# Attention with a mixture of experts: VectorE's first step reordered, and the transposes of W for heads 9 to 16 moved amid the values products

## The diff under test

On VectorE the copy of ident_r goes to the very front. Behind the maxima of head 0, the key of head 1 and the low part of the projection of head 3 now come ahead of the direct queries, and the low part of head 2's projection comes inside step 0, in the place of W group 3. TensorE projects head 2 ahead of the third and fourth maxima product of head 0, and head 3 ahead of the shift. The transposes of W groups 2 and 3 go from ahead of step 0 into the values products of steps 1 and 2, their high and low parts to the front of steps 2 and 3 on ScalarE and VectorE. SyncE lays out the high queries of heads 2 and 3 once their high part is there, then the keys, then the low queries. The waits on the reordered counters are set to match. No work is added or removed.

```diff
                     quad = end
 
 
+        WEIGHTS_IN = {(0, 1): 2, (0, 2): 3}
+        WEIGHTS_BEHIND = {(0, 2): 2, (0, 3): 3}
         TOKENS_IN = {(1, 1): 1, (1, 2): 2, (1, 3): 3}
         TOKENS_BEHIND = {(1, 2): 1, (1, 3): 2, (2, 0): 3}
         LOGITS_IN = {(1, 1): 0, (1, 2): 1, (1, 3): 2, (2, 0): 3}
 ...
 
 
             queries, keys = Step(0, 2), Step(0, 3)
-            sp.wait_ge(lo_ok, 1)
+            sp.wait_ge(hi_ok, 1)
             for s, half in ((queries, 0), (keys, 1)):
                 lay_out_queries(s, half, queries)
-                lay_out_low_queries(s, half, queries)
-            sp.wait_ge(lo_ok, 2)
+            sp.wait_ge(lo_ok, 1)
             for s, half in ((queries, 0), (keys, 1)):
                 lay_out_keys(s, half, keys)
                 lay_out_keys_again(s, half, keys)
+            sp.wait_ge(lo_ok, 2)
+            for s, half in ((queries, 0), (keys, 1)):
+                lay_out_low_queries(s, half, queries)
 
             def one_but_last(quad, k, batch):
                 if not (isinstance(quad, int) and (quad, k) == (EXPERTS_AT - 1, 3)):
 ...
             direct_queries(1, 3)
             direct_keys(1, 4)
             project_high(Step(0, 2))
+            project_high(Step(0, 3))
+            copy_shift(Step(0, 0))
             high_rows(0)
-            copy_shift(Step(0, 0))
-            project_high(Step(0, 3))
-            w_high(2)
-            w_high(3)
 
             def beside(quad, k):
 
 ...
 
             def ahead(quad, k):
 
+                if isinstance(quad, int) and (quad, k) in WEIGHTS_BEHIND:
+                    w_high(WEIGHTS_BEHIND[quad, k])
                 if isinstance(quad, int) and (quad, k) in TOKENS_BEHIND:
                     high_tokens(TOKENS_BEHIND[quad, k])
 
 ...
                 dve.tensor_tensor(lo_made[s.par][:, :], proj_bank(s)[:, :], hi_made[s.par][:, :].bitcast(fp32),
                                   ALU.subtract).then_inc(lo_ok, 1)
 
+            dve.wait_ge(const_ok, 1)
+            dve.tensor_copy(ident_r[:, :], ident[:, :]).then_inc(const_ok, 1)
             link(statistics(0))
             moments(0, NT)
             link(scales(0, 0, NT))
 ...
             w_low(0)
             direct_keys(0, 1)
             w_low(1)
-            direct_queries(0, 3)
-            dve.wait_ge(const_ok, 1)
-            dve.tensor_copy(ident_r[:, :], ident[:, :]).then_inc(const_ok, 1)
             maxima(Step(0, 0), range(NT))
             copy_shift(Step(0, 0))
+            direct_keys(1, 5)
+            project_low(Step(0, 3))
+            direct_queries(0, 3)
             direct_queries(1, 4)
-            project_low(Step(0, 2))
-            project_low(Step(0, 3))
-            direct_keys(1, 5)
-            w_low(2)
 
             def over_e(ap):
                 return ap.unsqueeze(2).to_broadcast([P, TILES, E])
 
             def ahead_of_maxima(quad, k):
+                if (quad, k) in WEIGHTS_BEHIND:
+                    w_low(WEIGHTS_BEHIND[quad, k])
                 if (quad, k) in TOKENS_BEHIND:
                     low_tokens(TOKENS_BEHIND[quad, k])
 
             def behind_first_maxima(quad, k):
                 if (quad, k) == (0, 0):
-                    w_low(3)
+
+                    project_low(Step(0, 2))
                 elif (quad, k) == (2, 1):
                     dve.wait_ge(logits_read, B)
                     link(dve.tensor_reduce(r1[:, 0, :], logits[:, :, :], AX.X, ALU.max))
 ...
                     if j == 0:
                         if s1.direct():
                             pe.wait_ge(direct_hi, 3 * s1.n + 3)
-                            pe.wait_ge(direct_lo, (1, 4)[s1.n])
+                            pe.wait_ge(direct_lo, (1, 2)[s1.n])
                         else:
                             pe.wait_ge(q_hh_in[s1.slot], s1.laid() * 32)
                             pe.wait_ge(k_hl_in[s1.slot], s1.laid() * 32)
 ...
                 if not isinstance(s1.n, int):
                     return
                 if s1.n == 1:
-                    pe.wait_ge(lo_ok, 2)
+                    pe.wait_ge(lo_ok, 1)
                 for (quad, k), b in LOGITS_IN.items():
                     if s1.n == quad * 4 + k + 2:
                         pe.wait_ge(logits_read, b + 1)
 ...
                 if not isinstance(s.n, int):
                     return
                 if s.n == 0:
-                    pe.wait_ge(w_ok, 4)
+                    pe.wait_ge(direct_lo, 4)
+                for (quad, k), j in WEIGHTS_BEHIND.items():
+                    if s.n == quad * 4 + k:
+                        pe.wait_ge(w_ok, j + 1)
                 for (quad, k), b in TOKENS_BEHIND.items():
                     if s.n == quad * 4 + k:
                         pe.wait_ge(xp_ok, b + 1)
 ...
             maxima(Step(0, 0), range(0, 2))
             pe.wait_ge(w_ok, 2)
             direct(DIRECT_K[1], 1, 1)
+            project(Step(0, 2))
             maxima(Step(0, 0), range(2, NT))
-            project(Step(0, 2))
+            pe.wait_ge(max_ok, 3)
+            project(Step(0, 3))
             shift(Step(0, 0))
-            project(Step(0, 3))
-            pe.wait_ge(qk_raw_in[1], 32)
-            pe.wait_ge(direct_lo, 3)
-            transpose_weights(2)
-            transpose_weights(3)
 
             def one(quad, k, batch):
                 s = Step(quad, k)
 ...
                         pe.wait_ge(xa_step, before.b * 3 + 3)
                     o = OUT[0][:, :]
                     for u in range(half * 2, half * 2 + 2):
+                        if u == NT - 1 and isinstance(quad, int) and (quad, k) in WEIGHTS_IN:
+                            pe.wait_ge(p_hi_ok, s.n * 2 + 2)
+                            pe.wait_ge(qk_raw_in[1], 32)
+                            transpose_weights(WEIGHTS_IN[quad, k])
                         if u == NT - 1 and isinstance(quad, int) and (quad, k) in TOKENS_IN:
 
                             pe.wait_ge(p_hi_ok, s.n * 2 + 2)
 ...
                     maxima(s1, range(0, 2))
                 if s.real():
                     if s.direct():
-                        pe.wait_ge(direct_lo, (2, 4)[s.n])
+                        pe.wait_ge(direct_lo, (3, 4)[s.n])
                     else:
                         pe.wait_ge(q_ml_in[s.slot], s.laid() * 16)
                         pe.wait_ge(k_1h_in[s.slot], s.laid() * 16)
```

## The computation

```python
xn = _layernorm(x)                       # x: 4 x 512 x 128, float32
x + attn(xn, Q, K, VO) + ffn(xn, wg, w1, b1, w2, b2)

def attn(x, Q, K, VO):                   # 16 heads, rank 64
    xq = jnp.einsum('btd,hrd->bthr', x, Q)
    xk = jnp.einsum('bud,hrd->buhr', x, K)
    scores = jnp.einsum('bthr,buhr->bthu', xq, xk) / sqrt(dim)
    attn = jax.nn.softmax(scores, axis=3)
    return jnp.einsum('bthu,bud,hde->bte', attn, x, VO)
# ffn: top-1 gate over 8 experts with a capacity, two products with relu for each expert
```

## Baseline

| | |
|---|---|
| time, median of 3 runs | 550.04 us (548.55 to 550.73) |
| profiled execution, its own time | 551.3 us |
| its span in the profile | 549.3 us |
| granted TensorE clock, mean | 0.997 of full speed |
| PE (TensorE matmuls) busy | 533.2 us, 97% |
| DVE (VectorE) busy | 451.2 us, 82% |
| ACT (ScalarE) busy | 410.5 us, 75% |
| POOL (GpSimd) busy | 245.2 us, 45% |
| chain that ended last | PE 88%, DVE 4%, DMA 3% |

### One profiled run, no edit

One profiled execution on the slowest core, in us unless ns is written; L12 is line 12 of the kernel. 1 busy time (PEld: TensorE's weight loads), 2 busy tenths in 40 slices (PEclk: granted clock), 3 DMA queues, 4 the chain that ended last, 5 costly groups with the idle time before them and its releaser, 6 DMA issues.

```text
span 549.3 us, 10202 instructions
## 1 busy us (share of the span) xinstructions
PE 533.2 (97%) x2785; PEld 440.7 (80%) x2785; DVE 451.2 (82%) x780; ACT 410.5 (75%) x734; POOL 245.2 (45%) x206
## 2 busy tenths in 40 slices
PE   7699999999999899999999999999999999999997
PEld 6467888888887788888888888888888888888876
DVE  5989888988888544788888888888888888888884
ACT  4667887889886121688888888888888888888884
POOL 6324964888865111485333277333332423333321
PEclk9999999999999989999999999999999999999999
DMA  5884767866655643255555555455555455455510
GB/s 153 142 162 101 132 146 153 222 173 182 168 138 141 188 122 113 67 148 144 127 134 134 126 143 122 120 123 126 134 134 126 121 125 120 122 128 134 144 48 19
DMA packets 58038, 72.87 MB, mean 133 GB/s; under 512 B 8752, under 2 KB 31568, under 8 KB 58000
## 3 DMA queue, kind: packets, MB, share of 16 engines
q1 hardware_dynamic: 55232, 65.72, 47.3%
q0 software_dynamic: 2048, 5.51, 5.7%
q10 hardware_dynamic: 720, 1.18, 0.9%
HBM read 11.29 MB, written 4.72 MB: 29 GB/s over the span
## 4 chain that ended last, share of the span: by engine, by line
PE 88%; DVE 4%; DMA 3%; issue 2%; SPq 2%; ACT 1%; POOL 0%; DVEq 0%; POOLq 0%; ACTq 0%
PE OUT L1338 10%; PE OUT L1340 10%; PE OUT L1339 10%; PE M L1223 10%; PE SC L1306 10%; PE SC L1307 10%; PE OUT L1374 10%; PE OUT L1262 3%; PE M L1457 2%; PE OUT L1263 2%; PE OUT L1264 2%; PE OUT L1457 2%; DMA k_1h<-hi_made 2%; PE M L1251 1%; DVE negmax L970 1%
## 5 line engine op out<-in xcount | busy, mean ns | idle before, releaser
L598 POOL TENSOR_TENSOR acc<-acc,y_sb 128x512 f32<-128x512 f32 x62 | 125.5, 2025 | 233.4 <-ACT y_sb L802 227.3
L970 DVE TENSOR_REDUCE negmax<-M 128x1 fp32r<-128x512 f32 x256 | 170.1, 685 | 29.4 <-PE M L1223 26.2
L1083 DVE TENSOR_TENSOR p_lo<-probs,p_hi 128x1024 fp32r<-128x1024 f32 x128 | 166.4, 1300 | 24.9 <-ACT p_hi L814 24.8
L809 ACT ACTIVATE probs<-SC 128x1024 f32<-128x1024 f32 x128 | 133.1, 1040 | 61.4 <-PE SC L1307 61.3
L814 ACT ACTIVATE p_hi<-SC 128x1024 fp32r<-128x1024 f32 x128 | 133.7, 1044 | 0.0
L1306 PE MATMUL SC<-q_hh,k_hl 128*128 128x512 f32 x256 | 100.8, 394 | 0.7 <-DVE W L939 0.6
L1223 PE MATMUL M<-k_hl,q_hh 128*128 128x512 f32 x256 | 96.8, 418 | 3.7 <-DVE negmax L970 1.9
L1338 PE MATMUL OUT<-p_hi,xa 128*128 128x512 f32 x252 | 100.3, 398 | 0.0
L1307 PE MATMUL SC<-q_ml,k_1h 128*128 128x512 f32 x256 | 100.0, 391 | 0.0
L1340 PE MATMUL OUT<-p_lo,xa 128*128 128x512 f32 x252 | 99.7, 395 | 0.0
L1339 PE MATMUL OUT<-p_hi,xa 128*128 128x512 f32 x252 | 99.6, 395 | 0.0
(11 more groups left out here) (193 smaller groups left out, 596.4 us busy)
## 6 DMA issues: line engine op xcount, KB each, us to landing
q_hh<-hi_made SPq DMA_DIRECT2D x122, 128.0 KB, 2.4
q_ml<-lo_made SPq DMA_DIRECT2D x61, 128.0 KB, 2.4
k_hl<-hi_made SPq DMA_DIRECT2D x60, 128.0 KB, 2.4
k_hl<-lo_made SPq DMA_DIRECT2D x60, 128.0 KB, 2.4
k_1h<-hi_made SPq DMA_DIRECT2D x60, 128.0 KB, 2.4
w_cur<-W SPq DMA_DIRECT2D x58, 128.0 KB, 2.1
w_cur<-in_L_ffn_w SPq DMA_DIRECT2D x16, 256.0 KB, 2.9
expert_rows_in<-eo POOLq DMA_DIRECT2D x4, 320.0 KB, 5.4
```

The lines of the kernel that those rows point to most:

```text
L598: pool.tensor_tensor(acc[:, b, :, :], acc[:, b, :, :], y_sb[s2.par][:, :, :], ALU.add).then_inc(acc_ok, 1)
L809: act.activation(probs[half][:, :], SC[half][:, :], ACT.Exp, scale=SCALE)
L970: dve.tensor_reduce(negmax[s.par][:, j % 2, j // 2 * 32:j // 2 * 32 + 1], M[j % 2][:, :], AX.X, ALU.max, negate=True).then_inc(max_ok, 1)
L1083: dve.tensor_tensor(lo, probs[half][:, :], hi.bitcast(fp32), ALU.subtract).then_inc(p_lo_ok, 1)
```

## Forecast, written ahead of the run

TensorE was taken to bound the kernel from about 30 us, with VectorE pacing the start. The terms, -0.8 - 0.2 + 1.06 + 0.5 = +0.56 us, led to 550.5 us, range 549.0 to 551.8 us.

## On the chip

Slower: a run takes 0.63% more time than it did.

The changed kernel takes 553.06 us (median of 4, 552.91 to 553.61) against 549.77 us of the kernel before on the same chip (median of 4): a ratio of 1.0063, interval 1.0044 to 1.0083. It is slower by 3.3 us, and the time lies outside the range that was given. The profiled execution took 552.91 us, with a span of 550.9 us, and its busy times hardly moved (TensorE 534.0 us, VectorE 452.2 us).

What follows compares the result with a forecast made beforehand.

Steps and rivals of the forecast that it cites:

- the sum: Whole kernel: the forecast's terms added up, -0.8 - 0.2 + 1.06 + 0.5 = +0.56 us.
- VectorE's maxima of head 1 start 0.8 us earlier: VectorE's start: with 1.24 us taken from its queue, the maxima of 20.95 us start an estimated 0.8 us earlier.
- So the wait at 29.12 ends about 0.8 us earlier: TensorE's matmul at 29.12 us: its 0.95 us wait for a maximum ends earlier, counted as -0.8 us.
- The early high queries end ScalarE's 2.27 us wait for k_1h, worth 0.2 us: ScalarE at 35.04 us: the wait for the k_1h transfer goes; TensorE is saturated there, so only -0.2 us.
- The transposes of W cost 1.06 us in their new place: TensorE, amid the values products: the eight moved transposes are paid in full, +1.06 us.
- the second low part of W another 0.5 us: Step 3, where VectorE is busy 4.90 of 5.00 us: this part may hold up TensorE, +0.5 us.
- TensorE is idle where the transposes stood "in any case": TensorE at 18.41 us: the eight transposes, 1.06 us, stood in time that was idle anyway.
- The strongest way to a slower kernel: Second score products of both steps wait for W's moved parts: 1.06 + 2.5 us, about 553.6 us; slower over 0.5%: 0.09.
- the moved work: W's transposes and low parts moved into later steps: +1.06 us for the transposes, +0.5 us for a low part.
- the gain at head 1: VectorE's start: the maxima of head 1 come 0.8 us earlier, counted as -0.8 us.

## Looking back

### Why the prediction was wrong

The forecast was 550.5 us, within 0.5% of before, and the kernel takes 553.06 us, slower by 0.63% (interval 0.44% to 0.83%). The main cause is a term that the sum did not have: **the two transfers that lay out the low queries (to q_ml) went to the end of SyncE's queue, and they are the ones that free the buffer lo_made, which VectorE has to write next.** With only these two moved ahead of the two copies of the keys, the changed kernel took 550.03 us, the time of the kernel before (ratio 1.0001, 0.9988 to 1.0014). With only SyncE's order changed in the kernel before, it took 552.88 us, 3.1 us more. Part of the lateness comes from VectorE's new order, which makes the low part that these transfers read at 20.83 instead of 18.29 us; that part was not run alone.

How it reaches the end: the low queries were issued by 23.1 us and landed at 28.04 us. At the shift of head 1 (a small matmul that comes once for each head) the changed kernel was 1.12 us ahead of the one before. VectorE then waited 1.60 us for them. TensorE waited 2.53 us instead of 0.95 for the maximum behind that, and its next products came 0.45 us later than before, not earlier. Then its granted clock was 0.54 and 0.60 of full speed for 4 us, with 0.43 us for a product instead of 0.23, eight in a row: 8 x 0.20 = 1.6 us. The wait accounts for 1.57 us (from 1.12 early to 0.45 late) and the clock for 1.6 us. From 1.12 us early the kernel was 2.02 us late at the shift of head 2, and TensorE, always busy from there, carried that to the end.

Point by point:

- **VectorE's maxima of head 1 start 0.8 us earlier.** Right in kind, too small in size: 1.44 us earlier (19.51 against 20.95 us). The forecast took two operations out of VectorE's queue ahead of them, the copy of ident_r and a low part of W, 1.24 us in all. A third one left it too, the low part of head 2's projection, 0.69 us, which the forecast named only as the replacement of another one further back. Against that, VectorE waited 0.56 us for the third maxima product of head 0, which now comes behind a projection. It is this third operation that makes the low queries ready later.
- **"So the wait at 29.12 ends about 0.8 us earlier."** This step failed. It followed VectorE's own queue from one operation to the next and took the buffer that the next one writes as free. In the kernel before it was: the low queries were then third and sixth in the queue of twelve, issued at 20.23 and 22.16 us. In the changed kernel they are the last two, VectorE waits 1.60 us for them, and TensorE's wait of 0.95 us becomes 2.53 us and ends at 29.57 us, 0.45 us later. The new order was read for what it brings forward, the high queries, and not for what it puts last.
- **The early high queries end ScalarE's 2.27 us wait for k_1h, worth 0.2 us.** The wait went away (what that is worth was not measured alone), but a last place in the queue does not: the change only chose another transfer for it. In the kernel before the key copy, in the last place, landed at 34.9 us and TensorE was busy all the time from 30 to 35 us. The low queries could not come late, because VectorE needed their source at 26.6 us, just ahead of the maximum that TensorE waited for.
- **The transposes of W cost 1.06 us in their new place, and the second low part of W another 0.5 us.** Right that they cost, and too large for the changed kernel: between the shifts of heads 2 and 4, where this work lies, it fell back by 0.77 us, with a wait of 0.35 us behind that second low part. With this part of the change alone, 1.47 us were lost there, but the wait in it, 0.67 us, was for ScalarE's copy of a values product (to o_sb) and not for VectorE. The kernel with it took 551.56 us, 1.8 us more than before.
- **TensorE is idle where the transposes stood "in any case".** Right for the busy time, and incomplete: with the transposes away it idled for 2.05 us in one piece, and its clock fell to 0.50 behind that. Of this stretch alone the changed kernel lost little, since VectorE set the pace there. With the gap filled by idle products and the clock up until 24 us, the kernel was slower, 555.93 us, because the low queries then landed later still, at 29.3 us, and VectorE waited 3.21 us for them.
- **The strongest way to a slower kernel was put at the moved parts of W, 553.6 us.** The time comes near the measured one and the mechanism does not: with the same moved work and the low queries earlier, the kernel takes 550.03 us.

Without the missing term the sum would have done: +0.56 us was forecast, and the changed kernel with the low queries ahead of the key copy stands at +0.24 us. The interval of that run, 0.7 us to either side, is wider than either figure, and the terms behind them missed in both directions: the gain at head 1 was 1.12 us and not 0.8, the moved work 0.77 us and not 1.56, and the half clock behind TensorE's idle time was in no term. So the agreement is in part luck. Alone in the kernel before, the moved weights cost 1.8 us; that the earlier maxima and layouts give most of this back is inferred from the difference and was not run alone.

What stays open: how the loss is shared between the wait and the clock, over many executions. In the one trace of the changed kernel they are about equal. In the kernel before with only SyncE's order changed, an execution at a mean clock of 0.999 took 549.50 us, and four at 0.990 to 0.995 took 552.08 to 554.98 us, which puts most of the loss on the clock. In the changed kernel with GpSimd's load of the output weights held back, where VectorE waited 1.65 us, the one execution at 1.000 took 550.92 us and seven at 0.988 to 0.994 took 552.35 to 555.17 us, which says the same. The changed kernel's own four do not show it: 553.61, 552.91, 552.91 and 553.20 us at 0.990, 0.992, 0.995 and 0.997. With TensorE kept busy by idle products during the wait, an execution at 0.999 still took 552.54 us, but in it VectorE waited 2.77 us instead of 1.60. Why the low queries land about 1 us later in the two kernels with filling products, where TensorE is quicker ahead of them, was not shown. The wait for the transfer to w_cur at head 11, up to 0.76 us of lag, was seen but not taken apart.

### What to carry to other kernels

When transfers of one queue are reordered, list for the one that ends up last both who reads what it writes and who waits to overwrite what it reads; here the second, a buffer of the low part, cost 3.0 us of 550. A gain on a queue of work counts only up to its next wait, so follow it past the next transfer before it goes into the sum. Work that fills idle time of TensorE costs little there and is paid where it is moved to, and what it leaves behind can be a gap that costs clock.

### What the runs showed of the hardware

The granted clock fell behind idle times between matmuls as short as 1.3 to 2.6 us. In the changed kernel it was 0.50 from 20 to 22 us behind an idle time of 2.05 us, and 0.54 from 30 to 32 us behind one of 2.53 us. In the changed kernel with the two transfers to q_ml moved ahead of the key copies it was 0.67 from 28 to 30 us and 0.50 from 30 to 32 us behind one of 1.26 us. In the kernel before with only the weights' transposes and parts moved it was 0.50 from 22 to 24 us behind one of 2.57 us. It did not always: behind 2.03 us of idle time it stayed at 1.00 in an execution of the kernel before with only SyncE's order changed, and behind 2.05 us in one of the changed kernel with filling products further on, during its later wait. The other executions of the kernel with SyncE's order changed had a mean clock of 0.990 to 0.995, and took up to 5.5 us longer than that one. So the same kernel can keep the clock behind such a wait in one execution, and lose several us in another; only the first of these has a trace.

A transfer of 128 KB from one buffer on the chip to another (q_hh, q_ml, k_hl, k_1h) lands 2.4 us after its issue in the median over the whole kernel. In the crowded start, with the busy share of the DMA engines at 0.98 to 1.19 from 20 to 28 us, the transfer to q_ml that VectorE waited for took 5.50 us, and in the kernel before the last one to k_1h took 8.85 us (26.01 to 34.86 us).
